# Attention with two heads per pair on TensorE's rows: scores and maxima as products over half the rows

## The chip, the cores and the metric

One core of one Trainium2 chip runs the whole program. The metric is the device time in microseconds (us) of one execution. Engines are named as the profile names them: PE is TensorE's matmul, PEld its weight load, DVE is VectorE, ACT is ScalarE, POOL is GpSimd, SP is SyncE, whose queue (SPq) issues the DMAs here.

## The reference

A decoder layer on x of 8 x 512 x 256: self attention with 16 heads of 16 features and rotary embedding, a residual and a layer norm; cross attention over a context of 8 x 512 x 256, again 16 heads of 16, a residual and a layer norm; then a mixture of experts. The part that the change touches is this, once for self attention and once for cross attention:

```python
attn = jnp.einsum('bhtd,bhsd->bhts', q, k) * scale
attn = jax.nn.softmax(attn, axis=-1)
out = jnp.einsum('bhts,bhsd->bhtd', attn, v)
```

## The kernel before

The program has two phases, `attention_phase` and, from about 1224 us on, `moe_phase`. The change lies in the first.

**Numbers in two parts.** Every value that goes through TensorE as fp32r is held as a high and a low part. A product of 16 features is then three products (high-high, high-low, low-high), and the kernel lays them under each other: the tile `qk` has the queries (index 0) and the keys (index 1) of each head as 3 x 16 = 48 rows. In the kernel before these lie at rows 0 to 47, rows 48 to 95 are zero, row 96 and row 97 of the queries hold the negated maximum of each query in two parts, rows 98 to 127 of the queries are zero, and the keys have ones from row 96 on. So a product over 96 rows gives plain scores, and a product over 128 rows gives scores less their maximum.

**Two score products per tile.** `scores_max` (L685) makes scores with the queries on the partitions, into one of NMX = 3 banks of `ps_max`; DVE reduces each of these to a negated row maximum (`maximum`, L509). `scores` (L697) makes the transposed scores, less the maxima, into one of NSC = 2 banks of `ps_sc`; ACT takes the exponential of each (L469). `head_outputs` (L710) multiplies the four heads' exponentials by the values, into four groups of 32 columns of `ps_out` (L724, 8 matmuls of 32 columns each time).

**Steps and halves.** One attention of one batch is an instance, and has 16 steps (STEPS): four groups of four heads (HG = 4), and for each group four blocks of 128 keys. A step has 4 scores, 4 maxima products, one `head_outputs` of the step before and the jobs of that step. The loop `half` of TensorE (L729) writes out this order for each step:

```python
for j in range(HG):
    if j == PV_AT:
        head_outputs(...)
    scores(cur, prv, s, j)
    scores_max(*ahead[j])
    if j == JOB_AT:
        for kind, n, b in tasks(h, s, k): job(kind, n, b, k)
```

PV_AT is 2 and JOB_AT is 3, so the order is score, maximum, score, maximum, outputs, score, maximum, score, maximum, jobs. The maxima products run 6 steps (LEAD) ahead of the scores. A batch has two halves of 16 steps, FIRST (self attention's scores) and SECOND (cross attention's), and `TASKS` (L40) lists by hand which job goes with which step: projections (`q`, `k`, `v`, `cq`, `ck`, `cv`, `w0`, `w1`; L614), transposes (`ot`, `nt`, `xt`; L650, L667) and `nm`. Every engine walks the same list; ACT and DVE do a step's tasks before the exponentials or the maxima of the next step.

**The way of the maxima.** Job `nm` stands at steps 2, 6, 10 and 14 of a half. TensorE transposes the 16 columns of maxima of a group (L682), ACT and DVE split them into a high and a low part in `mst` (L381, L493), and SP copies these into rows 96 and 97 of `qk` with one DMA for each part (`mrows`, L216, L221). The first score of the group waits for them (L706). TensorE takes its work in order, so what stands behind that score waits too.

**Filling `qk`.** Projections go through the tile `stage` to DRAM and come back as rows of `qk`: `stack` (L225) issues 6 DMAs of 128 KB for each group (L248), at steps 4, 8 and 12 and at the start of the next half, in the same SP queue as `mrows`. At step 3 of a FIRST half SP also stores keys and queries of cross attention (L284, L286), and `stack` waits for that store (L239).

**At the start** POOL (L319) and DVE (L480) clear `qk` and ACT (L369) writes its ones; TensorE, DVE and ACT begin the rest behind them.

Of the kernel before, what the change touches and what calls it, by code (L numbers as in the profile page):

```python
# [12 lines left out]
P = 128  # L13
B, T, D = 8, 512, 256
H, HD = 16, 16
TT = T // P
# [8 lines left out]
STEPS = NG * TT  # L25
NMAX = H * TT
EPS = 1e-5
HI, LO = 0, 1
SLOTS = 4

# [51 lines left out]
def attention_phase(nc, x, xT, cT, w_att, tables, b_cols, bo_rows, x2, hbm_self, hbm_ck, hbm_cq, slots_x, sums):  # L82
    with ExitStack() as ctx:
# [20 lines left out]
        rot = res[:, :, :].rearrange("p (a u) d -> p a (u d)", a=2)  # L104
        cosq = sb("cosq", [P, 2, T])
        stage = sb("stage", [P, FC, SLOTS, T], F32R)
        qk = sb("qk", [P, 2, H, T], F32R)
        va = sb("va", [P, 2, TT, H, 2 * HD])
        prob = sb("prob", [P, 2, HG, T])
        nm = sb("nm", [P, 2, HG * TT])  # L110
# [85 lines left out]
        def wait_done(eng, s, kind, b, n):  # L196

            if exists(b):
                eng.wait_ge(s, upto(kind, b, n))

        def columns(a):

            return slice(a * (NW // 2), (a + 1) * (NW // 2))
# [5 lines left out]
        def _(sp):  # L209
# [6 lines left out]
            def mrows(a, b, g):  # L216

                sp.wait_ge(read[f"nm{a}"], upto(f"nm{a}", b, g))
                for part in (HI, LO):
                    row = 96 + part  # L220
                    sp.dma_start(  # L221
                        qk[row:row + 1, 0, HG * g:HG * g + HG, :].rearrange("o h (c q) -> o (h c) q", q=P).bitcast(F32),
                        mst[:, g % 2, part, :].bitcast(F32)).then_inc(mrow_in[a][g % 2], 16)

            def stack(inst, before, g):  # L225

                a, b = inst
                m, rows = g // 2, slice(64 * (g % 2), 64 * (g % 2) + 64)
                if before:

                    free = before[1] * NMAX + 4 * TT * (g + 1)
                    free = free if isinstance(free, int) else sp.snap(sp.to_reg(free))
                if a == SELF:
                    sp.wait_ge(self_out[m], b * 16 + 16)
                else:
                    out_c = b * 16 + 16
                    out_c = out_c if isinstance(out_c, int) else sp.snap(sp.to_reg(out_c))
                    sp.wait_ge(ck_out, out_c)
                    sp.wait_ge(cq_out, out_c)  # L239
                if before:  # L240
                    sp.wait_ge(st_done[before[0]], free)
                for r, (qp, kp) in enumerate(((HI, HI), (HI, LO), (LO, HI))):
                    for s, part in ((0, qp), (1, kp)):
                        if a == SELF:
                            src = hbm_self[m, rows, 2 * s + part, :]
                        else:
                            src = (hbm_ck if s else hbm_cq)[rows, m, part, :]
                        sp.dma_start(qk[HD * r:HD * r + HD, s, HG * g:HG * g + HG, :].bitcast(F32),  # L248
                                     src.rearrange("(h d) t -> d h t", d=HD)).then_inc(stack_in[a][g], 16)

            spare_rows = [rows[B * T:, :].rearrange("(k p a) d -> k p a d", k=B, p=SPARE_P) for rows in (sums, x2)]
            shares = slots_x.rearrange("g p t d -> (g p t) d").rearrange("(k p a) d -> k p a d", k=B, p=P)
# [7 lines left out]
            def half(h, k):  # L260
                cur, nxt, prv = instances(h, k)
                last = cur or prv
                if h == SECOND and isinstance(k, int) and k == -1:

                    sp.wait_ge(consts, 7)
                    sp.wait_ge(w_hi, 1)
                    sp.wait_ge(w_ready, 1)

                if cur:
                    stack(cur, prv, NG - 1)  # L270
                if h == FIRST:
                    if exists(k + 1):
                        load("x", raw[:, :, :], xT, k + 1, (lo_done["c"], upto("c", k - 1, 0)) if exists(k - 1) else None)
                    if exists(k):
                        load("xin", xin[:, :, :], x, k, (read["w0"], upto("w0", k - 1, 1)) if exists(k - 1) else None)
                elif exists(k):
                    load("c", raw[:, :, :], cT, k, (lo_done["x"], upto("x", k + 1 if exists(k + 1) else k, 0)))
                for s in range(STEPS):
                    for kind, n, b in tasks(h, s, k):
                        if kind in ("nm0", "nm1"):  # L280
                            mrows(int(kind[2]), b, n)
                    if h == FIRST and s == 3 and exists(k - 1):
                        sp.wait_ge(lo_done["ck"], upto("ck", k - 1, 1))
                        sp.dma_start(hbm_ck, stage[:, :, 2:4, :].bitcast(F32)).then_inc(ck_out, 16)  # L284
                        sp.wait_ge(lo_done["cq"], upto("cq", k - 1, 1))
                        sp.dma_start(hbm_cq, stage[:, :, 0:2, :].bitcast(F32)).then_inc(cq_out, 16)  # L286
                    if h == SECOND and s in (3, 5) and exists(k + 1):
                        m = (s - 3) // 2
                        sp.wait_ge(lo_done["k"], upto("k", k + 1, m))
                        sp.dma_start(hbm_self[m], stage[:, m, :, :].bitcast(F32)).then_inc(self_out[m], 16)  # L290
                    if h == FIRST and s == 10 and exists(k):

                        sp.dma_start(shares[k, :, :, :], zeros[:, :].unsqueeze(1).to_broadcast([P, CLEAR, ROW])) \
                            .then_inc(cleared, 16)
                        for rows in spare_rows:
                            sp.dma_start(rows[k, :, :, :], zeros[0:SPARE_P, 0:D].unsqueeze(1).to_broadcast([SPARE_P, SPARE_A, D])) \
                                .then_inc(cleared, 16)
                    if h == FIRST and s == 13 and exists(k - 2):
                        wait_alone(sp, ln_done[CROSS], (k - 2) * TT + TT, consts_dma, 48)
                        sp.dma_start(x2_rows[k - 2, :, :, :], res[:, :, :]).then_inc(x2_out, 16)  # L300
                    if nxt and s % TT == 0 and s:
                        stack(nxt, last, s // TT - 1)
# [6 lines left out]
        def _(pool):  # L309
# [6 lines left out]
            nc.gpsimd.memset(eps[:, :, :], EPS).then_inc(consts, 1)  # L316
            nc.gpsimd.memset(one[:, :], 1.0).then_inc(consts, 1)
            nc.gpsimd.memset(zeros[:, :], 0.0).then_inc(consts, 1)
            nc.gpsimd.memset(qk[0:96, 1, :, :].bitcast(F32), 0.0).then_inc(consts, 1)  # L319
            pool.wait_ge(consts, 7)  # L320
            pool.wait_ge(consts_dma, 48)

            def split_lo(kind, b, n, out, value, high):
# [42 lines left out]
        def _(act):  # L366

            act.wait_ge(consts, 5)
            nc.scalar.activation(qk[96:P, 1, :, :].rearrange("p h t -> p (h t)"), one[96:P, :].to_broadcast([P - 96, H * T]),  # L369
                                 ACT.Copy).then_inc(w_hi, 1)  # L370
            for a in (SELF, CROSS):
                act.wait_ge(raw_w[a], 16)
# [12 lines left out]

            def mrow_wait(inst, g):
                a, b = inst
                act.wait_ge(mrow_in[a][g % 2], b * 64 + (g // 2) * 32 + 32)

            def head_outputs(inst, before, g):  # L390

# [85 lines left out]

        @block.vector
        def _(dve):
            nc.vector.memset(qk[:, 0, :, :].bitcast(F32), 0.0).then_inc(w_ready, 1)  # L480
            for a in (SELF, CROSS):
                dve.wait_ge(w_hi, 2 + a)
                nc.vector.tensor_tensor(w[:, LO, :, columns(a)], staged_w(a), w[:, HI, :, columns(a)].bitcast(F32),
# [14 lines left out]

            def maximum(inst, before, n):

                (a, b), g, r = inst, n // (HG * TT), n % (HG * TT)
                dve.wait_ge(smax_done[a], b * NMAX + n + 1)
                if r == 0:

                    if g >= 2:
                        dve.wait_ge(job_done[f"nm{a}"], upto(f"nm{a}", b, g - 2))
                    elif before:
                        dve.wait_ge(job_done[f"nm{before[0]}"], upto(f"nm{before[0]}", before[1], g + 2))
                nc.vector.tensor_reduce(nm[:, g % 2, r:r + 1], ps_max[:, n % NMX, :], axis=AX.X, op=ALU.max,  # L509
                                        negate=True).then_inc(max_done[a], 1)  # L510
# [92 lines left out]
        @block.tensor  # L603
        def _(pe):
            pe.wait_ge(w_ready, 2)
            pe.wait_ge(consts, 7)
            pe.wait_ge(w_hi, 1)

            def products(out, pairs):
# [74 lines left out]

            def scores_max(inst, before, n):  # L685

                (a, b), h, c = inst, n // TT, n % TT
                if n % (HG * TT) == 0:
                    pe.wait_ge(stack_in[a][h // HG], b * 96 + 96)
                if n >= NMX:  # L690
                    pe.wait_ge(max_done[a], b * NMAX + n - NMX + 1)
                elif before:
                    pe.wait_ge(max_done[before[0]], before[1] * NMAX + NMAX)
                nc.tensor.matmul(ps_max[:, n % NMX, :], qk[0:96, 0, h, P * c:P * c + P], qk[0:96, 1, h, :],  # L694
                                 start=True, stop=True).then_inc(smax_done[a], 1)

            def scores(inst, before, s, j):  # L697
# [5 lines left out]
                elif before:  # L703
                    pe.wait_ge(exp_done[before[0]], before[1] * NMAX + NMAX)
                if c == 0 and j == 0:
                    pe.wait_ge(mrow_in[a][g % 2], b * 64 + (g // 2) * 32 + 32)  # L706
                nc.tensor.matmul(ps_sc[:, n % NSC, :], qk[:, 1, h, P * c:P * c + P], qk[:, 0, h, :],  # L707
                                 start=True, stop=True).then_inc(st_done[a], 1)

            def head_outputs(inst, before, s):  # L710
# [960 lines left out]
```

## Time and profile before

| | |
|---|---|
| Median of 3 runs | 1680.54 us (1677.18 to 1683.46) |
| The profiled execution, own time | 1677.93 us |
| Its span, first to last instruction | 1676.0 us |
| Granted TensorE clock, mean | 0.942 |
| Attention phase | about 0 to 1224 us |
| PE busy | 1497.0 us (89%) |
| DVE busy | 1125.0 us (67%) |
| ACT busy | 919.0 us (55%) |

The profile is of one execution. A busy PE means that some matmul was in flight; a matmul's row shows the time from its start to its last result, and successive ones overlap, so the distance from start to start is what one costs. In the timeline `[0.98 <-DMA qk<-mst]` behind a row means that the engine stood idle for 0.98 us before it, and that this wait was ended by that DMA.

### The profile page before, as it was taken

How to read it: one execution, taken by the hardware profiler on the slowest of the kernel's cores; microseconds unless marked ns; L12 is line 12 of the kernel's file. 1: busy time of each engine (PE TensorE's matmuls, PEld its weight loads, DVE VectorE, ACT ScalarE, POOL GpSimd, SP SyncE). 2: the span in 40 equal slices, each digit the busy share in tenths (PEclk: the TensorE clock that was granted, in tenths of full speed). 3: DMA queues.
4: the chain of work that ended last, by engine and by line, in shares of the span. 5: the costliest groups of instructions: out<-in, count | busy, mean ns of one | idle time of the engine just before them, and what ended most of it. 6: DMA issues, size and time to landing. Idle time of an engine off the chain costs nothing. (4 is left out here: it accounts for less than half of the span.)

```text
span 1676.0 us, 27128 instructions
## 1 busy us (share of the span) xinstructions
PE 1497.0 (89%) x8424; PEld 990.1 (59%) x8424; DVE 1125.0 (67%) x2282; ACT 919.0 (55%) x1702; POOL 447.8 (27%) x412
## 2 busy tenths in 40 slices
PE   3887999999999999989999999986959898999994
PEld 2435455556555555555654555444338778999974
DVE  4736678788778778868877887845526754555566
ACT  3352566666556656756665665651625544565544
POOL 6023032023013003202301300001003553666664
PEclk9796999999999999999999999996968989999997
DMA  3617555564365545455446544507023533777662
GB/s 117 113 55 126 115 106 96 118 121 90 68 142 120 81 89 131 82 125 113 89 96 125 118 58 90 106 1 135 6 70 123 181 126 116 130 155 150 124 187 97
DMA packets 103989, 179.80 MB, mean 107 GB/s; under 512 B 14144, under 2 KB 59840, under 8 KB 101824
## 3 DMA queue, kind: packets, MB, share of 16 engines
q1 hardware_dynamic: 89280, 159.09, 42.3%
q0 software_dynamic: 14592, 19.41, 6.5%
q8 instruction: 42, 0.69, 0.2%
q14 instruction: 75, 0.61, 0.2%
HBM read 98.09 MB, written 79.30 MB: 106 GB/s over the span
## 5 line engine op out<-in xcount | busy, mean ns | idle before, releaser
L509 DVE TENSOR_REDUCE nm<-ps_max 128x1 f32<-128x512 f32 x1024 | 646.7, 681 | 176.2 <-PE ps_max L694 161.3
L469 ACT ACTIVATE prob<-ps_sc 128x512 f32<-128x512 f32 x1024 | 558.9, 598 | 330.3 <-PE ps_sc L707 315.1
L707 PE MATMUL ps_sc<-qk 128*128 128x512 f32 x1024 | 453.0, 446 | 48.1 <-DMA qk<-mst 31.2
L694 PE MATMUL ps_max<-qk 96*128 96x512 f32 x1024 | 427.6, 427 | 25.7 <-DVE nm L509 13.8
L707 PEld LDWEIGHTS ps_sc<-qk 128*128 128x128 f32 x1024 | 194.1, 191 | 342.8 <-ACT prob L469 278.7
L724 PE MATMUL ps_out<-prob,va 128*32 128x512 f32 x2048 | 276.2, 612 | 3.1 <-ACT prob L469 2.8
L694 PEld LDWEIGHTS ps_max<-qk 96*128 96x128 f32 x1024 | 203.6, 199 | 76.9 <-DVE nm L509 41.3
L1458 PE MATMUL ps_gu<-x2f,we 128*128 128x256 f32 (+1 forms) x1344 | 219.6, 318 | 4.6 <-ACT sg L1123 2.4
L1458 PEld LDWEIGHTS ps_gu<-x2f,we 128*128 128x128 f32 x1344 | 187.2, 189 | 21.3 <-DVE h L1349 3.1
L351 POOL TENSOR_TENSOR rstd<-mv,eps 128x2 f32<-128x2 f32 x32 | 6.3, 197 | 652.8 <-DVE mv L578 652.8
L1458 PE MATMUL ps_dn<-we,hf 128*128 128x256 f32 x864 | 127.0, 305 | 12.9 <-DVE totals L1432 10.6
L1458 PEld LDWEIGHTS ps_dn<-we,hf 128*128 128x128 f32 x864 | 120.8, 212 | 14.9 <-DVE hf L1353 14.2
L614 PE MATMUL ps_job<-xf,w 128*128 128x512 f32 x288 | 82.1, 424 | 24.1 <-POOL xf L326 19.0
L724 PEld LDWEIGHTS ps_out<-prob,va 128*32 128x32 f32 x2048 | 40.5, 108 | 94.3 <-issue 70.1
L1047 POOL DMA_INDIRECT slots_x<-x2in,scat x64 | 65.8, 1028 | 83.1 <-DVE r L1289 27.7
L614 PE MATMUL ps_job<-w,cf 128*128 128x256 f32 x576 | 81.7, 294 | 5.7 <-DVE cf L495 3.6
L614 PEld LDWEIGHTS ps_job<-w,cf 128*128 128x128 f32 x576 | 77.8, 200 | 9.7 <-DVE cf L495 4.2
L614 PEld LDWEIGHTS ps_job<-xf,w 128*128 128x128 f32 x288 | 55.7, 201 | 39.1 <-issue 20.6
L335 POOL TENSOR_TENSOR res<-res,trig 128x512 f32<-128x512 f32 x32 | 40.9, 1279 | 139.9 <-DVE res L526 139.9
L1061 POOL DMA_INDIRECT sums<-ys,dest x40 | 62.2, 1554 | 49.7 <-DVE dest L1390 26.3
L1061 POOL DMA_INDIRECT x<-ys,dest x40 | 62.0, 1550 | 31.4 <-ACT ys L1188 16.4
L326 POOL TENSOR_TENSOR xf<-raw,xf 128x1024 fp32r<-128x1024 f32 x8 | 21.3, 2661 | 145.5 <-ACT xf L381 145.5
(146 smaller groups left out, 1488.0 us busy)
## 6 DMA issues: line engine op xcount, KB each, us to landing
qk<-hbm_self SPq DMA_DIRECT2D x192, 128.0 KB, 5.3
hbm_self<-stage SPq DMA_DIRECT2D x16, 1024.0 KB, 4.0
qk<-hbm_cq SPq DMA_DIRECT2D x96, 128.0 KB, 5.0
qk<-hbm_ck SPq DMA_DIRECT2D x96, 128.0 KB, 5.5
slots_x<-zeros SPq DMA_DIRECT2D x8, 1360.0 KB, 5.8
xs<-slots_x SPq DMA_DIRECT2D x40, 272.0 KB
weraw<-w_moe SPq DMA_DIRECT2D x11, 768.0 KB
hbm_ck<-stage SPq DMA_DIRECT2D x8, 1024.0 KB, 4.3
```

The lines of the kernel that those rows point to most:

```text
L326: nc.gpsimd.tensor_tensor(out, value, high.bitcast(F32), ALU.subtract).then_inc(lo_done[kind], 1)
L335: nc.gpsimd.tensor_tensor(rot[:, c, :], rot[:, c, :], trig[:, 1, :], ALU.mult) \
L351: nc.gpsimd.tensor_tensor(rstd[:, at, :], mv[:, at, 1:2], eps[:, at, :], ALU.add) \
L469: nc.scalar.activation(prob[:, s % 2, j, :], ps_sc[:, (HG * s + j) % NSC, :], ACT.Exp, scale=HD ** -0.5).then_inc(exp_done[a], 1)
L509: nc.vector.tensor_reduce(nm[:, g % 2, r:r + 1], ps_max[:, n % NMX, :], axis=AX.X, op=ALU.max, negate=True).then_inc(max_done[a], 1)
L614: ins = nc.tensor.matmul(out, l(a), r(b), start=(n == 0 and k == 0), stop=(n == len(pairs) - 1 and k == len(parts) - 1))
L694: nc.tensor.matmul(ps_max[:, n % NMX, :], qk[0:96, 0, h, P * c:P * c + P], qk[0:96, 1, h, :], start=True, stop=True).then_inc(smax_done[a], 1)
L707: nc.tensor.matmul(ps_sc[:, n % NSC, :], qk[:, 1, h, P * c:P * c + P], qk[:, 0, h, :], start=True, stop=True).then_inc(st_done[a], 1)
L724: ins = nc.tensor.matmul(ps_out[32 * j:32 * j + 32, :], va[:, a, c, HG * g + j, :], prob[:, s % 2, j, :], start=(c == 0), stop=(c == TT - ...
L1047: nc.gpsimd.indirect_dma_start(rows_x, bass.IndirectOffsetOnAxis(ap=scat[:, q, c, t:t + 1], axis=0), xin[:, q, t, :], None, bounds_check=P ...
L1061: nc.gpsimd.indirect_dma_start(x2 if j // NCH else sums, bass.IndirectOffsetOnAxis(ap=dest[:, c, t:t + 1], axis=0), ys[:, c, t, :], None, ...
L1458: ins = nc.tensor.matmul(o, l(a), r(b), start=(n == 0 and k == 0), stop=(n == len(pairs) - 1 and k == len(parts) - 1))
```

## The change

Two heads now form a pair that shares the 128 rows of `qk`: the even head has rows 0 to 47 for its products and rows 48 and 49 for its maxima, the odd head has rows 64 to 111 and 112 and 113. `qk` has half as many columns. A score is a product over 50 rows and a maximum one over 48 rows, at row 0 or at row 64. `place_of` renumbers the maxima within a group such that the maximum behind a score of an even head is of an odd head, and the other way round, so that two products that follow each other lie on different halves of the rows. Because each DMA writes one half of the rows, `mrows` has 4 DMAs where it had 2, and `stack` 12 of half the size where it had 6. At the start POOL's clearing of `qk` is gone, DVE writes ones to 32 rows of the keys in place of clearing 128 rows of queries, and ACT's ones take half the columns.

```diff
+SIDE = 64
+NPROD = 3 * HD
...
-        qk = sb("qk", [P, 2, H, T], F32R)
+        qk = sb("qk", [P, 2, H // 2, T], F32R)
...
+        def place_of(n):
+
+            g, u, i = n // (HG * TT), n // TT % HG, n % TT
+            return 1 - i % 2, 2 * g + u // 2, 2 * (u % 2) + i // 2
...
                 for part in (HI, LO):
-                    row = 96 + part
-                    sp.dma_start(
-                        qk[row:row + 1, 0, HG * g:HG * g + HG, :].rearrange("o h (c q) -> o (h c) q", q=P).bitcast(F32),
-                        mst[:, g % 2, part, :].bitcast(F32)).then_inc(mrow_in[a][g % 2], 16)
+                    for par in range(2):
+                        row, of = SIDE * par + NPROD + part, slice(2 * TT * par, 2 * TT * par + 2 * TT)
+                        sp.dma_start(
+                            qk[row:row + 1, 0, 2 * g:2 * g + 2, :].rearrange("o h (c q) -> o (h c) q", q=P).bitcast(F32),
+                            mst[of, g % 2, part, :].bitcast(F32)).then_inc(mrow_in[a][g % 2], 16)
...
-                        sp.dma_start(qk[HD * r:HD * r + HD, s, HG * g:HG * g + HG, :].bitcast(F32),
-                                     src.rearrange("(h d) t -> d h t", d=HD)).then_inc(stack_in[a][g], 16)
+                        for par in range(2):
+                            row = SIDE * par + HD * r
+                            sp.dma_start(qk[row:row + HD, s, 2 * g:2 * g + 2, :].bitcast(F32),
+                                         src.rearrange("(h y d) t -> y d h t", y=2, d=HD)[par]).then_inc(stack_in[a][g], 16)
...
-            nc.gpsimd.memset(qk[0:96, 1, :, :].bitcast(F32), 0.0).then_inc(consts, 1)
...
-            nc.scalar.activation(qk[96:P, 1, :, :].rearrange("p h t -> p (h t)"), one[96:P, :].to_broadcast([P - 96, H * T]),
+            nc.scalar.activation(qk[96:P, 1, :, :].rearrange("p h t -> p (h t)"), one[96:P, :].to_broadcast([P - 96, H // 2 * T]),
...
-            nc.vector.memset(qk[:, 0, :, :].bitcast(F32), 0.0).then_inc(w_ready, 1)
+            nc.vector.memset(qk[32:SIDE, 1, :, :].bitcast(F32), 1.0).then_inc(w_ready, 1)
...
-                (a, b), g, r = inst, n // (HG * TT), n % (HG * TT)
+                (a, b), g = inst, n // (HG * TT)
+                par, pair, c = place_of(n)
+                r = 2 * TT * par + TT * (pair % 2) + c
...
-                (a, b), h, c = inst, n // TT, n % TT
+                (a, b), g = inst, n // (HG * TT)
+                par, pair, c = place_of(n)
+                rows = slice(SIDE * par, SIDE * par + NPROD)
...
-                nc.tensor.matmul(ps_max[:, n % NMX, :], qk[0:96, 0, h, P * c:P * c + P], qk[0:96, 1, h, :],
+                nc.tensor.matmul(ps_max[:, n % NMX, :], qk[rows, 0, pair, P * c:P * c + P], qk[rows, 1, pair, :],
...
-                nc.tensor.matmul(ps_sc[:, n % NSC, :], qk[:, 1, h, P * c:P * c + P], qk[:, 0, h, :],
+                rows = slice(SIDE * (h % 2), SIDE * (h % 2) + NPROD + 2)
+                nc.tensor.matmul(ps_sc[:, n % NSC, :], qk[rows, 1, h // 2, P * c:P * c + P], qk[rows, 0, h // 2, :],
```

The semaphore values that go with `mrow_in`, `stack_in` and `consts` are changed to match.

## Rows read from the trace of the kernel before

**Rows 1.** Busy time of each stretch (us; PE, PEld, DVE, ACT, POOL, clock, DMA, GB/s).
```profile
170.00:1118.00 948.00, 902.08 (x4889) 514.75 (x4887) 727.92 (x1348) 594.07 (x1132) 166.10 (x165) 0.99 0.49 100
1224.00:1676.00 452.00, 391.37 (x2719) 364.85 (x2712) 252.72 (x685) 216.06 (x389) 227.85 (x197) 0.90 0.53 135
```

**Rows 2.** Timeline, a step without a projection (start us, us, what, [idle before]).
```profile
503.17 1.07 PE L724 MATMUL ps_out<-prob,va 128*32 128x512 f32 x8
504.17 0.50 PE L707 MATMUL ps_sc<-qk 128*128 128x512 f32 x1
504.51 0.40 PE L694 MATMUL ps_max<-qk 96*128 96x512 f32 x1
504.70 1.09 ACT L469 ACTIVATE prob<-ps_sc 128x512 f32<-128x512 f32 x2 [1.19 <-PE ps_sc L707]
504.74 0.40 PE L707 MATMUL ps_sc<-qk 128*128 128x512 f32 x1
505.35 0.19 PEld L707 LDWEIGHTS ps_sc<-qk 128*128 128x128 f32 x1 [0.29 <-ACT prob L469]
506.50 1.06 PE L724 MATMUL ps_out<-prob,va 128*32 128x512 f32 x8
```

**Rows 3.** Timeline of PE, a step with scores and no maxima products.
```profile
96.23 1.06 PE L724 MATMUL ps_out<-prob,va 128*32 128x512 f32 x8
99.33 1.07 PE L724 MATMUL ps_out<-prob,va 128*32 128x512 f32 x8
```

**Rows 4.** Timeline, a step with four transposes and a projection.
```profile
541.29 1.06 PE L724 MATMUL ps_out<-prob,va 128*32 128x512 f32 x8
543.33 0.60 PE L650 MATMUL ps_job<-ident,on 128*128 128x128 f32 x4
543.66 1.48 PEld L614 LDWEIGHTS ps_job<-w,xf 128*128 128x128 f32 x12
545.19 0.40 PE L707 MATMUL ps_sc<-qk 128*128 128x512 f32 x1
546.23 1.07 PE L724 MATMUL ps_out<-prob,va 128*32 128x512 f32 x8
```

**Rows 5.** Timeline of PE, the outputs that open two like steps, one period apart.
```profile
413.09 1.06 PE L724 MATMUL ps_out<-prob,va 128*32 128x512 f32 x8
555.23 1.06 PE L724 MATMUL ps_out<-prob,va 128*32 128x512 f32 x8
```

**Rows 6.** Groups by line and form of DVE, from 170 to 1118 us.
```profile
L509 DVE TENSOR_REDUCE nm<-ps_max 128x1 f32<-128x512 f32 x868 | 549.0, 682 | 137.1 <-PE ps_max L694 122.3 <-issue 13.1
```

**Rows 7.** Timeline, the maxima's way to the next group's first score.
```profile
505.20 0.27 PE L682 MATMUL ps_job<-ident,nm 128*16 128x128 f32 x1
506.14 0.27 DVE L493 TENSOR_TENSOR mst<-ps_job,mst 16x128 fp32r<-16x128 f32 x1
506.44 1.20 SPq L221 DMA_DIRECT2D qk<-mst  x2
509.25 0.19 PEld L707 LDWEIGHTS ps_sc<-qk 128*128 128x128 f32 x1 [0.98 <-DMA qk<-mst]
```

**Rows 8.** Waits over the span (us in total, times, longest).
```profile
PE ps_sc L707 <- DMA qk<-mst: 31.2, 25, 3.7
```

**Rows 9.** Timeline, the longest of these waits in its period.
```profile
471.33 1.21 SPq L221 DMA_DIRECT2D qk<-mst  x2
476.43 0.19 PEld L707 LDWEIGHTS ps_sc<-qk 128*128 128x128 f32 x1 [2.64 <-DMA qk<-mst]
477.57 1.74 PE L724 MATMUL ps_out<-prob,va 128*32 128x512 f32 x8
```

**Rows 10.** Timeline, the issues of one group of `stack`.
```profile
531.78 2.67 SPq L248 DMA_DIRECT2D qk<-hbm_self  x6
```

**Rows 11.** Timeline of the start.
```profile
2.11 7.03 ACT L369 ACTIVATE qk<-one 32x8192 fp32r<-32x8192 f32 x1
14.15 4.66 POOL L326 TENSOR_TENSOR xf<-raw,xf 128x1024 fp32r<-128x1024 f32 x1 [5.36 <-ACT xf L381]
```

More of the change, by code:

```diff
@@ L263, in half @@
                 if h == SECOND and isinstance(k, int) and k == -1:
-                    sp.wait_ge(consts, 7)
+                    sp.wait_ge(consts, 6)
                     sp.wait_ge(w_hi, 1)
@@ L318, in _ @@
             nc.gpsimd.memset(zeros[:, :], 0.0).then_inc(consts, 1)
-            nc.gpsimd.memset(qk[0:96, 1, :, :].bitcast(F32), 0.0).then_inc(consts, 1)
-            pool.wait_ge(consts, 7)
+            pool.wait_ge(consts, 6)
             pool.wait_ge(consts_dma, 48)
@@ L387, in mrow_wait @@
                 a, b = inst
-                act.wait_ge(mrow_in[a][g % 2], b * 64 + (g // 2) * 32 + 32)
+                act.wait_ge(mrow_in[a][g % 2], b * 128 + (g // 2) * 64 + 64)
             def head_outputs(inst, before, g):
@@ L499, in maximum @@
             def maximum(inst, before, n):
-                (a, b), g, r = inst, n // (HG * TT), n % (HG * TT)
+                (a, b), g = inst, n // (HG * TT)
+                par, pair, c = place_of(n)
+                r = 2 * TT * par + TT * (pair % 2) + c
                 dve.wait_ge(smax_done[a], b * NMAX + n + 1)
-                if r == 0:
+                if n % (HG * TT) == 0:
                     if g >= 2:
@@ L605, in _ @@
             pe.wait_ge(w_ready, 2)
-            pe.wait_ge(consts, 7)
+            pe.wait_ge(consts, 6)
             pe.wait_ge(w_hi, 1)
@@ L685, in scores_max @@
             def scores_max(inst, before, n):
-                (a, b), h, c = inst, n // TT, n % TT
+                (a, b), g = inst, n // (HG * TT)
+                par, pair, c = place_of(n)
+                rows = slice(SIDE * par, SIDE * par + NPROD)
                 if n % (HG * TT) == 0:
-                    pe.wait_ge(stack_in[a][h // HG], b * 96 + 96)
+                    pe.wait_ge(stack_in[a][g], b * 192 + 192)
                 if n >= NMX:
@@ L705, in scores @@
                 if c == 0 and j == 0:
-                    pe.wait_ge(mrow_in[a][g % 2], b * 64 + (g // 2) * 32 + 32)
-                nc.tensor.matmul(ps_sc[:, n % NSC, :], qk[:, 1, h, P * c:P * c + P], qk[:, 0, h, :],
+                    pe.wait_ge(mrow_in[a][g % 2], b * 128 + (g // 2) * 64 + 64)
+                rows = slice(SIDE * (h % 2), SIDE * (h % 2) + NPROD + 2)
+                nc.tensor.matmul(ps_sc[:, n % NSC, :], qk[rows, 1, h // 2, P * c:P * c + P], qk[rows, 0, h // 2, :],
                                  start=True, stop=True).then_inc(st_done[a], 1)
```

## The prediction

> **What bounds the kernel now.** I began with the busy times by stretch [rows 1]: from 170 to 1118 us, the long middle of the attention phase, PE is busy 902 of 948 us at nearly full clock, DVE 728, ACT 594. The expert phase from 1224 us on has none of the changed lines and stays as it is. A busy PE is not yet a bound, so I read the timeline by steps, a step being the distance from one output product (L724) to the next. A step without a projection takes 506.50 - 503.17 = 3.33 us [rows 2], one with transposes and a projection 546.23 - 541.29 = 4.94 us [rows 4]. Score and maximum follow each other at 504.74 - 504.51 = 0.23 us, so a step's eight products are 1.86 us of it, and the outputs 1.0 us (503.17 to 504.17).
>
> The reader is to see two other limits in [rows 2]. First, the score at 505.35 waits for ACT: only two banks hold scores, and the exponentials of the two scores before take 1.09 us from 504.70. Second, DVE needs 549.0 / 868 = 0.63 us per maximum [rows 6], 2.5 us a step, before its other tasks.
>
> The pattern repeats: 413.09 and 555.23 are the same place of two successive batches [rows 5], 142.1 us and 32 steps apart. I went through all 32 of that period. 15 have a projection (14 take 4.5 to 4.9 us, one 9.3 with the turn of the loop), 5 have transposes alone (3.6 to 3.8), 7 have nothing or only an `nm` (3.3 to 3.4; in one of these with DVE's layer norm 4.7), and 5 stand out by a wait or what follows one. The period fits 948 / 142.1 = 6.7 times into the middle.
>
> **Part 1, pairs of products.** Score and maximum now lie on different halves of the rows. That such parts of the array work at once is shown here for columns only: eight output products of 512 columns, each of them over 0.5 us long, take 1.0 us together [rows 2]. For rows no trace shows it. Bounds for a pair: 0.23 us (the second is free) and 0.47 (nothing gained). The weight loads may still go one by one; twelve of them took 1.48 us with the last one's 0.19, so (1.48 - 0.19) / 11 = 0.117 each [rows 4], 0.235 for a pair. I take 0.25, nearest to that row: 0.22 us less per pair, 0.86 per step.
>
> **Part 2, changes of the array's shape.** After the outputs the first score takes 0.34 us to the next product where 0.23 is usual (504.17, 504.51 [rows 2]): its weights weren't loaded ahead. I put the way back at another 0.1, so a change and return costs 0.2 to 0.4, and take 0.4 for jobs, which until now had the shape of the scores and cost none. The Trainium skill says against this change that a change of tiling mode, not of the tile, drains TensorE (TensorEngine Tiling (Array Packing), Tiling Modes); the trace agrees for the outputs, with the 0.1 us above. By a free change the sum would be some 6 us per period better.
>
> A step with a projection so gains 0.86 - 0.4 = 0.45 us; 13 of them count (two lie ahead of the wait at 476 us, which fixes their end): 5.9 us. Of that DVE takes back some 1.2: in seven of them its tasks (projections of q and k, layer norm moments) and 2.5 us of maxima come to 4.4 to 4.6, more than the 4.0 to 4.5 that PE would need.
>
> **Part 3, the short steps.** Here the exponentials decide. The nearest row is a step in which the maxima products are missing altogether: 99.33 - 96.23 = 3.10 us [rows 3]. Making them free can't give more: 3.33 - 3.10 = 0.22 us. Six such steps: 1.3 us. The five with transposes drop to about 3.2: 2.0 us. With 0.5 for the clocked-down stretches after long waits the gross gain is 5.9 - 1.2 + 1.3 + 2.0 + 0.5 = 8.5 us per period.
>
> **Part 4, the maxima's way.** From the transpose at 505.20 over ACT, DVE and SP to the score at 509.25 it takes 4.05 us, and the score's 0.98 us of idle time ends with that DMA [rows 7]. The two DMAs are issued one by one in 1.20 us. Now there are four: 1.16 to 1.2 us more, with ACT's split, the next maxima and everything on TensorE behind that score. The way starts at the end of a step and must be over one step and two pairs later, so a shorter step makes the wait longer too. Eight such ways lie in a period. In three of the four where it ends last now, it grows by 1.16, less some 0.2 that the pairs ahead of the transpose and behind the wait give back (net 1.0 of each, 3.0 us); the fourth, at 471 us [rows 9], hangs on the store and on `stack`'s transfers and I leave it where it is, its steps' gains being left out above. At one more (the way at 491 us, with DVE late by the moments) I expect a new wait of 0.9 us, and 0.1 at the others: 4.0 us per period in all. Whole-span waits of this kind now total 31.2 us in 25 cases [rows 8]; I expect over 50.
>
> **Part 5, `stack`.** Six issues take 2.67 us [rows 10], 0.445 each; twelve take 5.3. In the middle they have six steps, some 26 us, so I cost them at nothing; the cover is LEAD, and if it went they would cost their 2.7 us for each group. They stand ahead of the next `mrows` in SP's queue, though, two and a half steps before it (about 10 us): enough, except at 471 us. The bytes stay the same. Bounds: 0 to 2.7 us in one place per period.
>
> **Part 6, start and edges.** ACT's ones take 7.03 us [rows 11] and now half, but the weights and x must land anyway; POOL's split of x (4.66 us at 14.15) may be less disturbed by DVE: -2 us, bounds 0 and -4. Where the pipeline is refilled (before 66 us, 115 to 170, 1118 to 1174) TensorE waits for `stack` and for `mrows`: twice 3.7 and once 2.5 more. The 32 edge steps without jobs gain as much as their maxima's ways lose, and the last `nm` of each edge loses 1.2. Together +9 us.
>
> **The sum.** (8.5 - 4.0) x 6.7 = 30 us gained, 9 given back: 21. The profiled execution took 1677.93 us (span 1676.0), so about 1657 by it; the median stands 2.6 higher, which makes 1660 against 1680.5.
>
> **The rivals.**
> A, the forecast: pairs work, a third to a half of their gain goes to the maxima's way. 1640 to 1675.
> B, the pairs give more: `mrows`' DMAs, half the size, land as early as before. Then the 4.0 per period and half of the 9 drop out: 8.5 x 6.7 = 57 less 4, about 1627. Against it: the issue alone takes 0.6 us each [rows 7].
> C, the full speed-up, all 1024 pairs at 0.23 less: 236 us, 1445. Against it stand [rows 3] and DVE's 728 us. The Trainium skill gives up to 2x for contractions of 64 rows or fewer (TensorEngine Tiling (Array Packing), Overview); its Performance Considerations name PSUM's evacuation as the next bound, and that the trace agrees with.
> D, the other side, one mechanism: the wait of a group's first score. It decides when it grows by a net 1.1 us or more in all eight places of a period, which eats the 8.5. At 471 us two DMAs land late, 476.43 being 5.1 us after the first issue, and after the idle 2.64 us the outputs take 1.74 us where 1.06 is usual [rows 9]: the clock fell. If the wait grows by 1.7 us at each of eight (13.6) and the clock falls behind two more (1.5 each), the period loses 8: 54 us, with 9 at the edges 1740 at worst, 1700 if half of the places are hit.
> E, the change doesn't do what it says: products on two halves of the rows don't overlap. Then nothing is gained, 0.4 us for each of 20 job steps (8) and at least 4 for the maxima's way come on top: 12 x 6.7 + 9 = 89 us, 1770.
>
> **How the numbers follow.** A 0.48, B 0.12, C 0.02, D 0.24, E 0.14. The range leaves out C, E and the worst of D: 1618 to 1715; A's own range is 1640 to 1675. About 0.5%, 8.4 us, is what can be told from no change. Faster by more: B, C and most of A, 0.56; within it: the rest of A and the mild part of D, 0.16; slower: D and E, 0.28.
>
> **What would show it.** In the changed profile, maximum behind score by some 0.01 to 0.12 us instead of 0.23; steps with a projection at 4.0 to 4.5 us, plain ones at 3.1; four `mrows` issues in 2.3 to 2.4 us and the way at 5.2; the waits of `ps_sc` on `qk<-mst` over 50 us; `stack` at 5.3 us per group; DVE's share from 0.77 up. The forecast is wrong if the maximum still starts 0.23 behind the score (E), if the waits stay near 31 us (B), or if clock and waits worsen at all groups (D).

## The result, and the profile after

The changed kernel takes 1750.53 us (median of 10 runs, 1740.62 to 1760.78) where the kernel before took 1681.5 in the same comparison: a ratio of 1.042, 95% interval 1.039 to 1.045. It is slower by 69 us; the forecast was 1660 and the range ended at 1715.

The page of the changed kernel, its line of busy times and the clock by slices:

```profile
PE 1487.6 (85%) x8424; PEld 869.7 (50%) x8424; DVE 1119.6 (64%) x2282; ACT 913.7 (52%) x1702; POOL 438.1 (25%) x411
PEclk8667859899999899898988988887757888999998
```

Every engine has slightly less to do than before and a smaller share of a longer span. The profiled run's mean granted clock is 0.863, not 0.942. A stretch near the start in the kernel before and, below it, the same stretch and that of [rows 1] in the changed one (columns as in [rows 1]):

```profile
60.00:115.00 55.00, 49.85 (x232) 21.16 (x235) 26.89 (x45) 37.44 (x71) 2.37 (x1) 0.96 0.31 76
```

```profile
60.00:115.00 55.00, 43.22 (x199) 12.85 (x195) 24.82 (x41) 30.75 (x60) 2.35 (x1) 0.75 0.22 70
170.00:1118.00 948.00, 844.16 (x4662) 390.50 (x4662) 703.03 (x1300) 561.58 (x1070) 161.18 (x160) 0.89 0.33 101
```

From 170 to 1118 us PE is busy for 844 us where it was 902 [rows 1], and gets through 4662 products where it was 4889. It isn't short of speed but waits more, and at a lower clock.

**The pairs do overlap.** A plain step, timeline of the changed kernel, against [rows 2]:

```profile
519.67 1.06 PE L738 MATMUL ps_out<-prob,va 128*32 128x512 f32 x8
520.67 0.50 PE L721 MATMUL ps_sc<-qk 50*128 50x512 f32 x1
520.67 0.72 PE L707 MATMUL ps_max<-qk 48*128 48x512 f32 x2
521.01 0.39 PE L721 MATMUL ps_sc<-qk 50*128 50x512 f32 x1
521.85 0.18 PEld L721 LDWEIGHTS ps_sc<-qk 50*128 50x128 f32 x1 [0.88 <-ACT prob L478]
522.92 1.06 PE L738 MATMUL ps_out<-prob,va 128*32 128x512 f32 x8
```

At the top of the step score and maximum start in the same hundredth of a microsecond; the next two pairs, behind the wait for ACT, start 0.09 apart. In [rows 2] 0.34 and 0.23 us lay between two products. This step takes 3.25 us, and the one at the very place of [rows 2] takes 3.17 instead of 3.33, because the next score waits for ACT, as expected. The step of [rows 4], with four transposes and a projection:

```profile
425.09 1.06 PE L738 MATMUL ps_out<-prob,va 128*32 128x512 f32 x8
426.94 0.66 PE L661 MATMUL ps_job<-ident,on 128*128 128x128 f32 x4
427.35 1.66 PE L625 MATMUL ps_job<-w,xf 128*128 128x256 f32 x12
428.94 0.50 PE L721 MATMUL ps_sc<-qk 50*128 50x512 f32 x1
429.62 0.64 PE L738 MATMUL ps_out<-prob,va 128*32 128x512 f32 x4
```

It takes 4.53 us where it took 4.94: 0.41 gained, 0.45 forecast.

**The time is lost where a group begins.** The maxima's way in the changed kernel, against [rows 7]:

```profile
67.80 0.28 PE L693 MATMUL ps_job<-ident,nm 128*16 128x128 f32 x1
68.92 0.28 DVE L502 TENSOR_TENSOR mst<-ps_job,mst 16x128 fp32r<-16x128 f32 x1
69.22 2.69 SPq L229 DMA_DIRECT2D qk<-mst  x4
73.18 0.47 PE L721 MATMUL ps_sc<-qk 50*128 50x512 f32 x1 [2.22 <-DMA qk<-mst]
73.84 1.26 PE L738 MATMUL ps_out<-prob,va 128*32 128x512 f32 x8
```

From transpose to score 5.38 us. The four issues take 2.69 us, not the 2.3 to 2.4 forecast; two took 1.2. And the outputs behind the wait take 1.26 us, where 1.06 is usual: the clock has begun to fall. The waits over the span, against 31.2 us in 25 cases [rows 8]:

```profile
PE ps_sc L721 <- DMA qk<-mst: 104.8, 58, 4.6
PEld ps_sc L721 <- DMA qk<-mst: 47.0, 15, 4.6
```

And what follows such a wait, from the place that answers to [rows 9]:

```profile
500.94 0.18 PEld L721 LDWEIGHTS ps_sc<-qk 50*128 50x128 f32 x1 [3.69 <-DMA qk<-mst]
502.02 1.93 PE L738 MATMUL ps_out<-prob,va 128*32 128x512 f32 x8
```

The weight load has been idle for 3.69 us (2.64 in [rows 9]), and the outputs take 1.93 us instead of 1.06: the lower level of the clock.

How often this happens I counted in the five full periods in the middle, which hold 40 such ways. The outputs next behind the group's first score are slow (over 1.1 us) at 3 of the 40 in the kernel before, and at 20 in the changed one. The same 3600 products in either, first before and then after:

```profile
298.70:993.26 694.56, 661.25 (x3601) 383.49 (x3600) 544.75 (x1011) 431.85 (x822) 132.75 (x130) 0.99 0.51 105
323.01:1038.94 715.93, 638.53 (x3602) 300.83 (x3601) 542.28 (x1011) 431.09 (x821) 132.13 (x130) 0.91 0.33 102
```

To see where the time went I take the starts of the output products of every 32nd step in both traces (us; a period is 32 steps):

| Stretch of steps | before | after | e1 | e2 | e6 |
|---|---|---|---|---|---|
| to the 16th | 114.6 | 125.2 | 116.6 | 123.2 | 133.5 |
| the next 32 (with a refill) | 184.1 | 197.9 | 174.0 | 190.8 | 193.6 |
| five full periods, mean of one | 138.9 | 143.2 | 132.0 | 146.8 | 132.1 |
| the next 32 | 125.2 | 134.8 | 121.3 | 133.3 | 122.4 |
| the last 16 or so (with a refill) | 105.0 | 115.4 | 109.4 | 112.1 | 125.8 |
| expert phase | 452.6 | 457.9 | 454.7 | 456.3 | 460.1 |

Of the 71 us between the two spans, 21.4 are lost in the five middle periods, 44 at the edges, and 5 in the expert phase, which the change doesn't touch and which takes 451 to 460 us over all the runs. The table is of one execution of each kernel; that of e1 is its fastest (1637.61 us, its median is 1652.21).

### The profile page after: what moved, and what is told of

It reads as the page before. It is cut to its first block and busy times, and to the rows that moved or that the text cites. A ratio compares the mean times of both kernels' runs of the same rounds, so it can differ in the third digit from the quotient of the medians.

```text
span 1747.0 us, 27669 instructions
## 1 busy us (share of the span) xinstructions
PE 1487.6 (85%) x8424; PEld 869.7 (50%) x8424; DVE 1119.6 (64%) x2282; ACT 913.7 (52%) x1702; POOL 438.1 (25%) x411
## 5 line engine op out<-in xcount | busy, mean ns | idle before, releaser
L721 PE MATMUL ps_sc<-qk 50*128 50x512 f32 x1024 | 442.3, 513 | 125.8 <-DMA qk<-mst 104.8
L707 PE MATMUL ps_max<-qk 48*128 48x512 f32 x1024 | 464.7, 531 | 29.0 <-DVE nm L520 19.6
L721 PEld LDWEIGHTS ps_sc<-qk 50*128 50x128 f32 x1024 | 183.6, 210 | 484.1 <-ACT prob L478 276.7
L738 PE MATMUL ps_out<-prob,va 128*32 128x512 f32 x2048 | 327.7, 717 | 4.9 <-ACT prob L478 3.5
L707 PEld LDWEIGHTS ps_max<-qk 48*128 48x128 f32 x1024 | 190.5, 212 | 78.3 <-DVE nm L520 64.4
L625 PE MATMUL ps_job<-xf,w 128*128 128x512 f32 x288 | 90.2, 456 | 21.7 <-POOL xf L335 16.5
```

The lines of the kernel that those rows point to most:

```text
L625: ins = nc.tensor.matmul(out, l(a), r(b), start=(n == 0 and k == 0), stop=(n == len(pairs) - 1 and k == len(parts) - 1))
L707: nc.tensor.matmul(ps_max[:, n % NMX, :], qk[rows, 0, pair, P * c:P * c + P], qk[rows, 1, pair, :], start=True, stop=True).then_inc(smax_d ...
L721: nc.tensor.matmul(ps_sc[:, n % NSC, :], qk[rows, 1, h // 2, P * c:P * c + P], qk[rows, 0, h // 2, :], start=True, stop=True).then_inc(st_ ...
L738: ins = nc.tensor.matmul(ps_out[32 * j:32 * j + 32, :], va[:, a, c, HG * g + j, :], prob[:, s % 2, j, :], start=(c == 0), stop=(c == TT - ...
```

## The experiments

Theory 1 says that the four small DMAs make the maxima's rows late, that TensorE stands idle and that its clock falls behind. Theory 2 says that products over half of the rows keep the clock low or let it recover late, whatever the waits. The ratios below are to the kernel before, run beside each. Edits of semaphore values are left out of the diffs.

**e1: two DMAs that write one row of both halves each.**

```diff
-                    for par in range(2):
-                        row, of = SIDE * par + NPROD + part, slice(2 * TT * par, 2 * TT * par + 2 * TT)
+                    row = NPROD + part
...
-                            qk[row:row + 1, 0, 2 * g:2 * g + 2, :].rearrange("o h (c q) -> o (h c) q", q=P).bitcast(F32),
-                            mst[of, g % 2, part, :].bitcast(F32)).then_inc(mrow_in[a][g % 2], 16)
+                            qk[row:row + SIDE + 1:SIDE, 0, 2 * g:2 * g + 2, :].rearrange("y h (c q) -> y (h c) q", q=P).bitcast(F32),
+                            mst[:, g % 2, part, :].bitcast(F32)).then_inc(mrow_in[a][g % 2], 16)
```

> The changed kernel, but each mrows DMA writes one row of both halves (rows 48 and 112, then 49 and 113), so two DMAs per group as before the change, with the same bytes; nothing else differs. Theory 1 (the longer way of the maxima makes TensorE idle for over 2 us, and the clock falls behind each such wait): the way shrinks from 5.4 to about 4.1 us, the waits of ps_sc on qk<-mst from 104.8+47.0 to under 60 us, the mean clock rises from 0.863 to 0.93 or more, 1645 to 1675 us. Theory 2 (products over half of the rows hold the clock down or let it recover late, whatever the waits): waits shrink alike, but the clock stays under 0.90 and the time is 1690 to 1725 us.

Measured: 1652.21 us, ratio 0.983 (0.978 to 0.989), clock 0.908. One edit turns 4.2% slower into 1.7% faster. The way, in e1's timeline, and its waits:

```profile
99.72 0.28 PE L692 MATMUL ps_job<-ident,nm 128*16 128x128 f32 x1
101.39 1.03 SPq L228 DMA_DIRECT2D qk<-mst  x2
103.74 0.81 PE L720 MATMUL ps_sc<-qk 50*128 50x512 f32 x2 [0.85 <-DMA qk<-mst]
```

```profile
PE ps_sc L720 <- DMA qk<-mst: 24.1, 17, 3.6
PEld ps_sc L720 <- DMA qk<-mst: 20.7, 13, 2.3
```

Way 4.02 us, issues 1.03 us. Time and waits are theory 1's. The clock is neither's: 0.908 lies between the two forecasts, so something of theory 2 is left. Within e1's own runs 1637.61 us goes with 0.908 and 1661.82 with 0.890.

**e2: the kernel before with four DMAs.**

```diff
-                    row = 96 + part
-                    sp.dma_start(
-                        qk[row:row + 1, 0, HG * g:HG * g + HG, :]...
+                    for two in range(2):
+                        row, h0, of = 96 + part, HG * g + 2 * two, slice(2 * TT * two, 2 * TT * two + 2 * TT)
+                        sp.dma_start(
+                            qk[row:row + 1, 0, h0:h0 + 2, :]...
```

> The kernel before, but each of its two mrows DMAs cut into two of half the size, four per group. Theory 1: the wait of the first score grows by 1.2 to 1.6 us in most of the 64 groups and the clock drops behind some, 0.90 to 0.93: 1710 to 1750 us, that is, most of the 69 us that the change cost. Theory 2: only the waits grow, the clock recovers at once and stays at 0.94: 1690 to 1715 us.

Measured: 1750.95 us, ratio 1.039 (1.035 to 1.042), clock 0.92. Nothing of the pairing is in this kernel, and it is as slow as the changed one. Its timeline, first the way and then the clock behind a wait:

```profile
73.58 0.28 PE L683 MATMUL ps_job<-ident,nm 128*16 128x128 f32 x1
74.81 2.69 SPq L222 DMA_DIRECT2D qk<-mst  x4
78.76 0.47 PE L708 MATMUL ps_sc<-qk 128*128 128x512 f32 x1 [1.70 <-DMA qk<-mst]
...
535.11 0.19 PEld L708 LDWEIGHTS ps_sc<-qk 128*128 128x128 f32 x1 [2.13 <-DMA qk<-mst]
536.74 1.94 PE L725 MATMUL ps_out<-prob,va 128*32 128x512 f32 x8
```

The way takes 5.18 us. The same place waited 0.98 us before [rows 7]; now it is 2.13, and the outputs take 1.94 us. So a place that cost nothing but its wait has crossed over to where the clock falls too. In the five middle periods of e2 slow outputs follow behind 17 of the 40 ways, three or four in each period, where the kernel before has 3 in all. A long wait doesn't always bring it: at 608 us TensorE is idle for 2.28 us and the outputs take 1.06.

How much of it is waiting and how much is clock? The five periods in e2, against the line of the kernel before above:

```profile
313.95:1048.02 734.07, 682.34 (x3601) 390.57 (x3600) 545.10 (x1011) 433.26 (x822) 132.42 (x130) 0.96 0.49 99
```

They take 39.5 us more. TensorE's idle time just before the 40 first scores grows from 21.6 to 47.6 us, which is 26 of these, or 5.2 per period. The same products keep PE busy for 682.34 us and not 661.25, so the other 13.5 go with the clock. From e1 to the changed kernel the same count gives 37 us of waiting (23.2 to 60.3) in 56.

**e3: products over half of the rows without pairs.** All heads lie at rows 0 to 49 (the clearing at the start is changed to match, left out here).

```diff
-                    row = 96 + part
+                    row = 48 + part
...
-                ... qk[0:96, 0, h, P * c:P * c + P], qk[0:96, 1, h, :]
+                ... qk[0:48, 0, h, P * c:P * c + P], qk[0:48, 1, h, :]
...
-                ... qk[:, 1, h, P * c:P * c + P], qk[:, 0, h, :]
+                ... qk[0:50, 1, h, P * c:P * c + P], qk[0:50, 0, h, :]
```

> The kernel before with the products over 48 and 50 rows, all heads at rows 0 to 49, so no two products can overlap; two mrows DMAs and six stack DMAs as before. It has the half-row products and the changes of array shape at each job without pairing, and a start that differs slightly (a clearing of 32 rows, not 96). Theory 1: clock as before, 0.93 to 0.945; the shape changes cost 0.2 to 0.4 us at each of some 130 job steps: 1700 to 1735 us. Theory 2: the clock falls below 0.90, and the time is 1740 us or more.

Measured: 1908.12 us, ratio 1.133 (1.128 to 1.139), clock 0.832: theory 2, and by more than it asked. Its waits of `ps_sc` on `qk<-mst` are 13.1 us on the weight load (23.0 in the kernel before) and none of them is longer than 1.7, so they aren't the reason. The stretch at the start, in e3:

```profile
60.00:115.00 55.00, 54.83 (x154) 26.14 (x155) 27.25 (x41) 24.68 (x44) 0.00 (x0) 0.50 0.18 35
```

PE is busy for 54.83 of 55 us and the clock stays at 0.50, its lower level (1.2 GHz), throughout; the kernel before is at 0.96 here with PE busy for less (49.85 us). Both come in at 0.50 (45 to 60 us), out of a stretch of maxima that wait for DVE. A second reading, of where the clock is full (timeline of PE, a step with transposes and a projection of q):

```profile
523.31 1.06 PE L725 MATMUL ps_out<-prob,va 128*32 128x512 f32 x8
528.57 1.06 PE L725 MATMUL ps_out<-prob,va 128*32 128x512 f32 x8
```

5.26 us; the step at the same place of a period takes 4.89 in the kernel before:

```profile
445.19 1.06 PE L724 MATMUL ps_out<-prob,va 128*32 128x512 f32 x8
450.08 1.06 PE L724 MATMUL ps_out<-prob,va 128*32 128x512 f32 x8
```

The changes of the array's shape around the jobs cost 0.37, where 0.4 was forecast.

**e4: the wait filled with work.** The changed kernel with 12 products ahead of the first score of a group.

```diff
                 if c == 0 and j == 0:
+                    for _ in range(12):
+                        nc.tensor.matmul(ps_sc[:, n % NSC, :], w[:, HI, 0, 0:P], w[:, HI, 0, 0:T],
+                                         start=True, stop=True)
```

> The changed kernel with 12 extra products of 128 rows and 512 columns (into the score bank that the first score then overwrites) ahead of each wait for the maxima's rows, 2.8 us of added TensorE work in each of 64 groups. Theory 1: the wait is filled, the clock stays up, 0.93 or more, and in spite of 180 us more work the time falls from 1750 to 1690 to 1725 us. Theory 2: the clock stays near 0.87 elsewhere and the time is 1750 us or more.

Measured: 1763.97 us, ratio 1.048 (1.046 to 1.050), clock 0.935. The clock does as theory 1 says, the time doesn't: 1690 to 1725 us were expected. No wait of `ps_sc` on `qk<-mst` is left, but 2.8 us of work stand at all 64 places, of which 33 had an idle time of 1.6 us or more in the changed kernel and 29 had less than 1.2. Bought with this much work, a full clock wasn't worth it; how much the low clock costs can't be read from this run.

**e5: the kernel before with twelve `stack` DMAs.**

```diff
-                        sp.dma_start(qk[HD * r:HD * r + HD, s, HG * g:HG * g + HG, :]...
+                        for two in range(2):
+                            h0 = HG * g + 2 * two
+                            sp.dma_start(qk[HD * r:HD * r + HD, s, h0:h0 + 2, :]...
```

> The kernel before, but each of the six stack DMAs per group cut into two of half the size, twelve as in the change. The theory so far puts the loss on mrows' four DMAs and costs stack's twelve at nearly nothing in the middle: 1681 to 1695 us, at most 3 us more at each of the three places where TensorE starts an attention afresh. Rival: SP's queue or the transfers delay the next mrows too: waits of ps_sc on qk<-mst well above 54 us and 1700 us or more.

Measured: 1668.15 us, ratio 0.993 (0.991 to 0.995): faster than expected, and outside the range on the good side. Twice the issues, and yet a gain. The issues by line of e5 and, below, of the changed kernel:

```profile
qk<-hbm_self SPq DMA_DIRECT2D x384, 64.0 KB, 3.2
```

```profile
qk<-hbm_self SPq DMA_DIRECT2D x384, 64.0 KB, 2.3
```

By the median they land 3.2 and 2.3 us after the issue, where those of 128 KB took 5.3 (page of the kernel before). Where it helps is the place of [rows 9]: there the maxima's rows were in 5.1 us after their first issue, in e5 3.5 (467.60 to 471.1 us), TensorE's idle time before that score falls from 2.4 to 1.4 us, and in all five middle periods of e5 no outputs are slow. So this half of the change's DMAs is a small gain.

**e6: each maximum on the half of its score.** As e1, with one more edit.

```diff
-            return 1 - i % 2, 2 * g + u // 2, 2 * (u % 2) + i // 2
+            return i % 2, 2 * g + u // 2, 2 * (u % 2) + i // 2
```

> The kernel of e1 (two mrows DMAs) with each maximum on the same half of the rows as the score before it, so that a score and its maximum follow each other and only the maximum and the next score can overlap. If the overlap of the pairs is what brings e1 its time, one product in each stretch of two pairs is exposed again: about 0.23 us at each of two places of a step, of which steps without jobs hide most: 25 to 60 us over e1's 1652. If pairing gains nothing because the exponentials set the pace, 1645 to 1660 us.

Measured: 1696.47 us, ratio 1.008 (1.004 to 1.011), clock 0.872. It is 44 us over e1, as expected, but by luck, since the reason given isn't the one: its middle periods take 132.1 us, e1's 132.0 (table above). The exposed product doesn't come about, as e6's timeline of PE shows:

```profile
431.19 0.50 PE L720 MATMUL ps_sc<-qk 50*128 50x512 f32 x2
431.52 0.40 PE L706 MATMUL ps_max<-qk 48*128 48x512 f32 x2
431.85 1.06 PE L737 MATMUL ps_out<-prob,va 128*32 128x512 f32 x8
```

In the program a score and its maximum, both on one half, come before the next score and its maximum on the other. In the trace both scores start within 0.01 us and then both maxima: the second score has overtaken the first maximum. Two scores start so at 146 places of the five middle periods. So TensorE takes its work in order only within a half of the rows; a wait for a semaphore still holds up both, as at 500.94 us above. The step at the place of [rows 2] does go back to 3.33 us, from 3.17 in e1, but the one at that of [rows 4] takes 4.40 and not 4.53. Nearly all of the loss is at the edges, and there at a low clock. A stretch of 93 us near the end of e6's attention phase, and a like one of e7's, below:

```profile
1137.00:1230.00 93.00, 82.15 (x252) 31.00 (x252) 44.06 (x77) 33.37 (x66) 3.66 (x6) 0.50 0.12 34
```

```profile
1130.00:1229.00 99.00, 86.20 (x287) 31.90 (x288) 40.22 (x73) 38.89 (x74) 2.43 (x4) 0.50 0.05 14
```

For over 90 us, with PE busy for 87 to 88% of them, the clock stays at its lower level. The kernel before has 1.00 in its last steps (1174 to 1220 us, behind its own refill), with PE busy for 92%.

**e7 and e8: one step more for the rows.** e7 is e1, and e8 the kernel before, each with LEAD 7 and the `nm` jobs at steps 1, 5, 9 and 13.

```diff
-LEAD = 6
+LEAD = 7
...
-        6: [("nm0", 2, 0)], ...
+        5: [("nm0", 2, 0), ("cv", 1, -1)], ...
```

> The kernel of e1 with the maxima one step further ahead (LEAD 7) and each nm job one step earlier, so that the maxima's rows have a whole step more to arrive. Theory 1: waits of ps_sc on qk<-mst fall from 45 us to under 10, the clock rises, 1600 to 1640 us. Theory 2: the waits go, yet the clock stays near 0.91 and the time within 15 us of e1's.

> The kernel before with LEAD 7 and each nm job one step earlier, nothing else. The waits of ps_sc on qk<-mst (31.2 and 23.0 us, partly the same time) nearly go: 1640 to 1665 us. It says how much of e7's time belongs to the paired rows.

Measured: e7 1663.58 us, ratio 0.989 (0.983 to 0.994), clock 0.892; e8 1691.26, ratio 1.006 (1.004 to 1.008), clock 0.939. The waits on `qk<-mst` fall to 15.4 and 11.2 us in e7, yet it is no faster than e1: the case of theory 2. Nor is e8 faster than the kernel before, where 1640 to 1665 us were expected. With two DMAs little is left to gain from the way itself. An `nm` now stands in a step with a projection, and the projection waits for DVE's split of the maxima (`mst`), 11.2 us in e7 and 7.8 in e8. And the longest wait remains, since the rows' DMAs stand right behind `stack`'s in SP's queue there (issued at 473.27 us in e8, the first score at 480.30).

**e9 and e10: the high part first.** e9 is e1 and e10 is e5, each with this edit:

```diff
-                sp.wait_ge(read[f"nm{a}"], upto(f"nm{a}", b, g))
                 for part in (HI, LO):
+                    sp.wait_ge((hi_done, read)[part][f"nm{a}"], upto(f"nm{a}", b, g))
```

> The kernel of e1 (two mrows DMAs), in which SP issues the DMA of the high parts as soon as ACT has made them and waits for DVE only before that of the low parts. The way of the maxima gets shorter by up to 0.5 us. If the wait for it is still what costs e1 time, the waits of ps_sc on qk<-mst (24.1 and 20.7 us) halve and the time is 1625 to 1648 us; if the clock's late recovery or DVE is what is left, 1645 to 1658 us.

> The kernel before with the twelve stack DMAs of e5 and the early issue of e9, products as before. The best that the unpaired products give with the same DMAs: 1650 to 1668 us if the wait counts, 1665 to 1670 if not. Its distance to e9 is what pairing is worth with like DMAs: 15 to 30 us.

Measured: e9 1645.78 us, ratio 0.983 (0.979 to 0.987); e10 1661.35, ratio 0.989 (0.987 to 0.991). e9's median is the lowest of all, though its interval doesn't set it apart from e1, and lies in both of the ranges expected for it. Its waits fall from 24.1 and 20.7 us to 16.8 and 19.3, not by half. Their medians are 16 us apart, 0.9%: that is what the paired rows are worth when both have the better DMAs, with a clock of 0.90 in e9 and 0.944 in e10.

**e11: a little filling.** e1 with 4 of e4's products.

> The kernel of e1 with 4 extra products of 128 rows ahead of each group's first score, 0.9 us of TensorE work for each of 64 groups, some of it inside waits. If low clock costs e1 much (its low stretches add up to 195 us where the kernel before has 120) the clock rises to 0.93 and the time stays within 10 us of 1652 or falls below it; if the clock costs little, the time rises by 30 to 60 us.

Measured: 1679.51 us, ratio 1.000 (0.998 to 1.003), clock 0.915. 64 x 4 products at 0.23 us are 59 us of work, and the time rises by 27 over e1, between the two forecasts (at most 10, or 30 to 60) and near the second; the clock rises to 0.915 and not to 0.93. Part of the work fell into waits.

**e12: the changed kernel with LEAD 7**, its four DMAs as they are; the edit is that of e7.

> The changed kernel with its four mrows DMAs, but the maxima one step further ahead (LEAD 7) and each nm job one step earlier. If what costs is that the rows arrive late, and not the DMAs as such, the waits of ps_sc on qk<-mst fall from 104.8+47.0 to 20 to 50 us (the one behind stack's transfers stays, as in e7 and e8) and the time comes to within 15 us of e7's 1664. If the four DMAs cost something else (SP's queue, transfers that collide), 1700 us or more.

Measured: 1676.96 us, ratio 0.997 (0.994 to 1.000), clock 0.896. Waits in e12:

```profile
PE ps_sc L720 <- DMA qk<-mst: 27.3, 9, 4.6
PEld ps_sc L720 <- DMA qk<-mst: 19.6, 5, 4.3
```

The DMAs are all still there, and 74 us are gone with their lateness. It comes to within 13 us of e7, so four DMAs that have room cost little besides. e1 took away the cause of the delay, e12 gave it room, and both bring the time back to that of the kernel before or below.

## Why the prediction was wrong

**What failed is part 4, the price of the maxima's way.** It said 1.16 us more for each way and 4.0 per period. e2 adds these DMAs alone, and the period grows by 146.8 - 138.9 = 7.9 us and the run by 3.9%. In the changed kernel they cost more still: 143.2 us per period against e1's 132.0, so 11.2. Three things were wrong. The issue of the small DMAs takes 2.69 us for four where I reckoned 2.3 to 2.4, so the way grew from 4.05 to 5.2 or 5.4. The wait of [rows 9], which I left where it was, grew too, from 2.64 to 3.69 idle us. And I let the clock fall only behind that longest wait. [Rows 9] had shown that it falls behind 2.64 idle us; with the added DMAs about four ways of a period go to 1.7 us of idle time or more (2.13 in the row of e2), and most of these bring a slow stretch on top. Of e2's 7.9 us, 5.2 are waiting and 2.7 go with the clock.

**The sum.** By the spans the forecast gained 21 us and 71 were lost, so it missed by 92. The middle: 4.5 us per period were to be gained and 4.3 are lost, 8.8 apart, or 44 in the five periods of the table. Of these 8.8, 7.2 are part 4 (11.2 for 4.0) and 1.6 the gross gain (6.9 in e1 for 8.5). The edges of the table: 9 us less 1.7 periods of 4.5 makes about 1 us forecast, 44 found. The expert phase has the last 5.

**Rival D** had the mechanism, wait and clock together, with a chance of 0.24 and 1700, 1740 at worst. It asked for a wait that grows by 1.1 us or more at all eight ways; it grew at five, at four of them by 1 us or more, and the middle loses 4.3 us per period where D at worst had 8. It is the edges, also 9 us there, that take the time past 1740.

**Part 6, the edges, failed too.** e2 has 30.5 of the 44 us without any pairing (8.6, 6.7, 8.1 and 7.1 over the kernel before). Half of the rest lies in the stretch with the first refill, 7.1 us more than e2, where the clock is 0.77 (125.15 to 323.01 us) and e2's 0.91. That half-row products can leave a low clock low is shown by e3 and e6. That this makes up the whole difference between what the four DMAs cost the kernel before (67 us by the medians of e2's comparison and its ratio 3.9%) and what they cost the changed one (98 us from e1 to it) is argued, not shown; the wait itself also grew more there (7.4 us per period against 5.2).

**Part 1 was right:** the pairs overlap, rival E is out. The Trainium skill says that products in different row groups run at once (TensorE: Matmul & The Clock Gate, Part 3); the trace agrees, with starts in the same hundredth of a microsecond.

**Part 2 was right:** 0.37 us for the changes of shape at a job step (e3), 0.4 forecast.

**Part 3 was nearly right in its steps and too high in its sum:** plain steps at 3.17 to 3.25 us, 3.10 forecast. The gross gain of parts 1 to 3, 8.5 us per period, has its measure in e1, which has the two DMAs back: 138.9 - 132.0 = 6.9. About 2.8 of these come with the smaller `stack` DMAs (e5's periods take 136.1), so that 4.1 are left for the pairs, half of the 8.5. Some steps with a projection gained nothing (4.65 us before, 4.75 in e1). e1 also has a lower clock in its middle (0.96) than e5 (1.00); how much that takes isn't shown.

**Part 5 had the wrong sign:** `stack`'s twelve issues were to cost 0 to 2.7 us in one place per period, and bring 12 us over the run (e5), with transfers that land sooner.

**Rival B,** with 1627 for a way no longer than before, comes closest to e1's 1652. Of the 25 us between them some 11 are the gross gain (6.7 periods of 1.6 us); for the rest e1's clock of 0.908 stands against 0.942, but its price isn't shown.

## What to carry to other kernels

A layout change is also a change of its DMAs: count the issues on every chain that a waiting engine hangs on, and price the engine's idle time with the clock behind it, not the delay alone; a wait that grows from 0.98 to 2.13 us can bring a slow stretch with it (e2). When a layout splits a DMA in two, look for an access pattern that writes both parts at once (here a stride of 64 partitions: one edit, 98 us). And where the exponentials or maxima already set the pace of many steps, overlapping the products gives little: 0.9% here (e9 against e10).

## What the runs showed of the hardware

- Products over 48 and 50 rows can leave the clock low for long once it is low: PE busy for 54.83 of 55 us at 0.50 (e3), 82.15 of 93 at 0.50 (e6). With 96 and 128 rows the kernel before has 0.96 in the first of these stretches and 1.00 in its last steps. What brings it back up in the end, as it does in e3 too, no run shows.
- With nearly as many long waits in the middle (20 and 19 of 40 first scores behind 1.6 idle us or more), the changed kernel has a clock of 0.91 there and e2, with its full rows, 0.96.
- Four small DMAs, one behind the other, take SP 2.69 us, two of twice the size 1.03 (e1) to 1.2. DMAs of 64 KB in place of 128 KB land after 3.2 or 2.3 us in place of 5.3, and doubling their number was a gain of 0.7% (e5).
- Products on the two halves of the rows overlap: 425 of the 640 scores in the five middle periods of the changed kernel start within 0.02 us of a maximum. And each half goes at its own pace: in e6 a score starts some 0.33 us ahead of the maximum that precedes it in the program but lies on the other half.
